# Splitting expert weights in six small pieces, one a tile, and rounding attention weights in eighteen small steps

## The edit

A load of six tiles is split in six pieces, one behind each tile: two halves of the columns of each half of fc, then two halves of pj's tiles. A load of four tiles is split in four. The rounding of the second attention's weights moves to loads 1 to 5 and is done in eighteen steps: a maximum for each of eight rows of blocks, the scale, its reciprocal, and for each row two instructions (scale and clip above; clip below and add the constant that rounds). The constant is taken off again where ScalarE copies the transposed weights. Counts of semaphores follow.

```diff
+        def pieces(load):
+            if LOAD_TILES[load] == T0:
+                return [("fc", 0, 0, 3), ("fc", 0, 3, 6), ("fc", 1, 0, 3), ("fc", 1, 3, 6), ("pj", None, 0, 3), ("pj", None, 3, 6)]
+            return [("fc", 0, 0, 4), ("fc", 1, 0, 4), ("pj", None, 0, 2), ("pj", None, 2, 4)]
+        WHOLE_AT = [(load, j) for load in range(1, 5) for j in range(4)] + [(5, 0), (5, 1)]
...
             def load0(n):
-                sp.wait_ge(w_lo_done[n % 2], 4 * (n // 2))
+                sp.wait_ge(w_lo_done[n % 2], split_lo(n - 2))
...
-                        act.activation(w_qkv_t[:, kc, 0:4 * DC], PB[3 + kc][0:DC, 0:4 * DC], ACT.Copy).then_inc(wint_t_ready, 1)
+                        act.activation(w_qkv_t[:, kc, 0:4 * DC], PB[3 + kc][0:DC, 0:4 * DC], ACT.Copy, bias=-MAGIC).then_inc(wint_t_ready, 1)
...
             def weights_hi(load, piece):
-                s, w = load % 2, LOAD_TILES[load]
+                s = load % 2
+                kind, kc, first, end = pieces(load)[piece]
                 act.wait_ge(raw_in[s], 32 * (load // 2 + 1))
-                if piece < 2:
-                    ins = act.activation(fc_hi[:, s, piece, 0:w * HT], fc_raw[:, s, piece, 0:w * HT], ACT.Copy)
+                if kind == "fc":
+                    cols = slice(first * HT, end * HT)
+                    act.activation(fc_hi[:, s, kc, cols], fc_raw[:, s, kc, cols], ACT.Copy).then_inc(w_hi_done[s], 1)
                 else:
-                    ins = act.activation(pj_parts[:, s, 0:w, 0:D], pj_raw[:, s, 0:w, :], ACT.Copy)
-                ins.then_inc(w_hi_done[s], 1)
+                    act.activation(pj_parts[:, s, first:end, 0:D], pj_raw[:, s, first:end, :], ACT.Copy).then_inc(
+                        w_hi_done[s], 1)
...
-                    if j <= 2 and load + 1 < LOADS:
-                        if j == 2 and load > E0 * y:
+                    if load + 1 < LOADS and j < len(pieces(load + 1)):
+                        if j == entry_pieces(load + 1) and load > E0 * y:
                             dve.wait_ge(pj_mm[y], tiles_to(y, load - 1))
                         weights_lo(load + 1, j)
-                    if y == 0 and j >= 3 and load <= 2:
-                        whole_weights(3 * load + j - 3)
+                    if y == 0 and (load, j) in WHOLE_AT:
+                        whole_weights(WHOLE_AT.index((load, j)))
...
-                if piece < 2:
-                    settle(dve.tensor_reduce(wq_amax[:, part], wq_raw[:, part], X, ALU.max, apply_absolute_value=True))
-                elif piece == 2:
+                if piece < 8:
+                    settle(dve.tensor_reduce(wq_amax[:, piece:piece + 1], wq_raw[:, piece], X, ALU.max,
+                                             apply_absolute_value=True))
+                elif piece == 8:
                     settle(dve.tensor_scalar(wq_scale[:], wq_amax[:], 1.0 / 127.0, SMIN, ALU.mult, ALU.max))
-                elif piece == 3:
+                elif piece == 9:
                     settle(dve.reciprocal(wq_inv[:], wq_scale[:]))
-                elif piece < 6:
-                    settle(dve.tensor_tensor(wq_int[:, part], wq_raw[:, part],
-                                             wq_inv[:, part].unsqueeze(2).broadcast_to([DC, 4, D]), ALU.mult))
-                elif piece == 6:
-                    settle(dve.tensor_scalar(wq_int[:], wq_int[:], MAGIC, MAGIC, ALU.add, ALU.subtract))
-                elif piece == 7:
-                    dve.tensor_scalar(wq_int[:], wq_int[:], -128.0, 127.0, ALU.max, ALU.min).then_inc(wint_ready, 1)
+                else:
+                    k = piece - 10
+                    then(dve.tensor_scalar(wq_int[:, k], wq_raw[:, k], wq_inv[:, k:k + 1], 127.0, ALU.mult, ALU.min))
+                    dve.tensor_scalar(wq_int[:, k], wq_int[:, k], -128.0, MAGIC, ALU.max, ALU.add).then_inc(wint_ready, 1)
...
             layernorm(1)
             split_x(1, E0)
             route(0, E0, 2, comb0)
-            weights_lo(0, 2)
+            weights_lo(0, 4)
+            weights_lo(0, 5)
             ffn(0, E0)
```

More of the change, by code:

```diff
@@ L439, in tiles_to, with entry_pieces, split_hi, split_lo @@
             return sum(LOAD_TILES[E0 * y:load + 1])
+        def pieces(load):
+            if LOAD_TILES[load] == T0:
+                return [("fc", 0, 0, 3), ("fc", 0, 3, 6), ("fc", 1, 0, 3), ("fc", 1, 3, 6), ("pj", None, 0, 3), ("pj", None, 3, 6)]
+            return [("fc", 0, 0, 4), ("fc", 1, 0, 4), ("pj", None, 0, 2), ("pj", None, 2, 4)]
+        def entry_pieces(load):
+            return sum(kind == "fc" for kind, *_ in pieces(load))
+        def split_hi(load, piece):
+            return sum(len(pieces(n)) for n in range(load % 2, load, 2)) + piece + 1
+        def split_lo(load):
+            return sum(2 * len(pieces(n)) - entry_pieces(n) for n in range(load % 2, load + 1, 2))
+        def entry_lo(load):
+            return split_lo(load) - 2 * (len(pieces(load)) - entry_pieces(load))
+        WHOLE_AT = [(load, j) for load in range(1, 5) for j in range(4)] + [(5, 0), (5, 1)]
         K_HEADS_ACT = (4, 5)
@@ L472, in load0 @@
             def load0(n):
-                sp.wait_ge(w_lo_done[n % 2], 4 * (n // 2))
+                sp.wait_ge(w_lo_done[n % 2], split_lo(n - 2))
                 load(n % 2, t["fc0"][n], t["pj0"][n], T0)
             def load1(n):
-                sp.wait_ge(w_lo_done[n % 2], 4 * ((E0 + n) // 2))
+                sp.wait_ge(w_lo_done[n % 2], split_lo(E0 + n - 2))
                 if n == 1:
@@ L628, in entry @@
                     if kind == "h" and tiles[x].j == 0:
-                        pe.wait_ge(w_lo_done[tiles[x].slot], 4 * (tiles[x].load // 2) + 2)
+                        pe.wait_ge(w_lo_done[tiles[x].slot], entry_lo(tiles[x].load))
                     for n in range(2):
@@ L651, in project @@
                     if j == 0:
-                        pe.wait_ge(w_lo_done[s], 4 * (tiles[x].load // 2 + 1))
+                        pe.wait_ge(w_lo_done[s], split_lo(tiles[x].load))
                     for n in range(2):
@@ L770, in _ @@
             turn_back(0)
-            pe.wait_ge(wint_ready, 1)
+            pe.wait_ge(wint_ready, 8)
             turn_weights(0)
@@ L1008, in turned_weights @@
                     if hr == 0:
-                        act.activation(w_qkv_t[:, kc, 0:4 * DC], PB[3 + kc][0:DC, 0:4 * DC], ACT.Copy).then_inc(wint_t_ready, 1)
+                        act.activation(w_qkv_t[:, kc, 0:4 * DC], PB[3 + kc][0:DC, 0:4 * DC], ACT.Copy, bias=-MAGIC).then_inc(wint_t_ready, 1)
                     else:
-                        act.activation(w_qkv_t[:, kc, 4 * DC:6 * DC], PB[5 + kc][0:DC, 0:2 * DC], ACT.Copy).then_inc(act_done, 1)
-                        act.activation(w_proj_t[:, kc, :], PB[5 + kc][0:DC, 2 * DC:4 * DC], ACT.Copy).then_inc(wint_t_ready, 1)
+                        act.activation(w_qkv_t[:, kc, 4 * DC:6 * DC], PB[5 + kc][0:DC, 0:2 * DC], ACT.Copy, bias=-MAGIC).then_inc(act_done, 1)
+                        act.activation(w_proj_t[:, kc, :], PB[5 + kc][0:DC, 2 * DC:4 * DC], ACT.Copy, bias=-MAGIC).then_inc(wint_t_ready, 1)
             def weights_hi(load, piece):
-                s, w = load % 2, LOAD_TILES[load]
+                s = load % 2
+                kind, kc, first, end = pieces(load)[piece]
                 act.wait_ge(raw_in[s], 32 * (load // 2 + 1))
-                if piece < 2:
-                    ins = act.activation(fc_hi[:, s, piece, 0:w * HT], fc_raw[:, s, piece, 0:w * HT], ACT.Copy)
-                else:
-                    ins = act.activation(pj_parts[:, s, 0:w, 0:D], pj_raw[:, s, 0:w, :], ACT.Copy)
-                ins.then_inc(w_hi_done[s], 1)
+                if kind == "fc":
+                    cols = slice(first * HT, end * HT)
+                    act.activation(fc_hi[:, s, kc, cols], fc_raw[:, s, kc, cols], ACT.Copy).then_inc(w_hi_done[s], 1)
+                else:
+                    act.activation(pj_parts[:, s, first:end, 0:D], pj_raw[:, s, first:end, :], ACT.Copy).then_inc(
+                        w_hi_done[s], 1)
             def ffn(y):
@@ L1086, in _ @@
                     if 2 * j + n in (0, 1):
-                        weights_hi(0, n)
+                        weights_hi(0, 2 * n)
+                        weights_hi(0, 2 * n + 1)
             for n in range(2):
@@ L1100, in _ @@
                                cls_cols(o0[:, j].rearrange("p b s -> p (b s)")), ACT.Copy).then_inc(o0_act, 1)
-            weights_hi(0, 2)
+            weights_hi(0, 4)
+            weights_hi(0, 5)
             layernorm(1)
@@ L1149, in _ @@
                 if n == 0:
-                    act.wait_ge(w_lo_done[0], 4 * (E0 // 2 + 1))
-                    act.wait_ge(w_lo_done[1], 4 * (E0 // 2))
+                    act.wait_ge(w_lo_done[0], split_lo(E0))
+                    act.wait_ge(w_lo_done[1], split_lo(E0 - 1))
                 act.activation(v1_flat[:, 4 * n:4 * n + 4, :].rearrange("p b (h d) -> p b h d", h=NH), whole,
@@ L1338, in weights_lo @@
```

(36 more changed lines are left out.)

## What the kernel has to compute

```python
# first expert layer: 8 experts of width 768, two per token
h = jnp.einsum('btc,che->bthe', x, wf)      # all experts, then those chosen
h = jax.nn.gelu(h, approximate=True)
o = jnp.einsum('bthk,hce->btcke', h, wp)    # weighted by top_p and summed

# second attention: weights rounded to 8 bits, a scale per output channel
def fq_weight(w, bits=8):
    amax = jnp.max(jnp.abs(w), axis=1, keepdims=True)
    scale = jnp.maximum(amax / 127, 1e-08)
    q = jnp.clip(round(w / scale), -128, 127)
    return q * scale
```

## Baseline

| | |
|---|---|
| time, median of 3 | 341.9 us (341.59 to 342.23) |
| profiled execution | 344.13 us, span 342.3 us |
| PE busy | 290.1 us (85%) |
| DVE busy | 258.6 us (76%) |
| ACT busy | 207.2 us (61%) |
| chain that ended last, by engine | PE 50%, DVE 31%, ACT 12%, issue 4% |
| weight rounding, DVE, mean | 942 ns (reduction, x2), 949 ns (multiplication, x2), 949 and 951 ns (whole tile, one each), two more under 200 ns |

### Its profile

How to read it: one execution, slowest core, us unless ns; L and a number is a source line. 1 busy time by engine, 2 the same in 40 slices (tenths; PEclk the granted TensorE clock), 3 DMA queues, 4 the chain that set the end, 5 groups by cost and what they waited for, 6 DMA issues and landing times.

```text
span 342.3 us, 6186 instructions
## 1 busy us (share of the span) xinstructions
PE 290.1 (85%) x2351; PEld 263.4 (77%) x2351; DVE 258.6 (76%) x719; ACT 207.2 (61%) x489; POOL 14.2 (4%) x39
## 2 busy tenths in 40 slices
PE   8999989898989999999978307199877889999991
PEld 7979658898988999999967205068655479999991
DVE  1355767879888888889766899889858679888851
ACT  1063466575666867768738498687032777777750
POOL 0530000000000000000010001400000000000000
PEclk9999989999999999999999855589899999999997
DMA  7980016415050531200000000002400035542401
GB/s 249 317 265 1 2 19 234 166 33 190 5 192 2 192 113 53 107 3 0 2 0 2 0 2 2 0 0 67 149 3 0 0 99 171 159 156 90 96 0 47
DMA packets 10572, 27.28 MB, mean 80 GB/s; under 512 B 1368, under 2 KB 2216, under 8 KB 10544
## 3 DMA queue, kind: packets, MB, share of 16 engines
q1 hardware_dynamic: 10096, 26.20, 23.3%
q0 software_dynamic: 448, 0.70, 0.7%
HBM read 26.44 MB, written 0.45 MB: 79 GB/s over the span
## 4 chain that ended last, share of the span: by engine, by line
PE 50%; DVE 31%; ACT 12%; issue 4%; DMA 1%; DVEq 0%; ACTq 0%
PE bank L601 21%; PE bank L660 7%; PE bank L581 5%; ACT hid_hi L1043 4%; PE bank L699 4%; PE bank L645 3%; PE bank L643 3%; DVE hidden_area L1363 3%; DVE fc_lo L1344 2%; PE bank L571 2%; ACT fc_hi L1019 2%; DVE hid_lo L1368 2%; DVE pj_parts L1347 2%; ACT pj_parts L1021 1%; DVE bn L1264 1%
## 5 line engine op out<-in xcount | busy, mean ns | idle before, releaser
L1043 ACT ACTIVATE hid_hi<-hidden_area 128x260 fp32r<-128x260 f32 x144 | 55.6, 422 | 45.5 <-DVE hidden_area L1363 44.5
L601 PE MATMUL bank<-hid_hi,pj_parts 128*128 128x260 f32 x288 | 76.9, 288 | 4.9 <-DVE hid_lo L1368 4.9
L1368 DVE TENSOR_TENSOR hid_lo<-hidden_area,hid_hi 128x260 fp32r<-128x260 f32 x144 | 56.3, 427 | 10.1 <-ACT hid_hi L1043 1.1
L601 PEld LDWEIGHTS bank<-hid_hi,pj_parts 128*128 128x128 f32 x288 | 54.1, 188 | 6.7 <-DVE hid_lo L1368 6.0
L1036 ACT ACTIVATE hidden_area<-bank 128x260 f32<-128x260 f32 x144 | 48.3, 376 | 5.8 <-PE bank L645 5.3
L601 PE MATMUL bank<-xt_hi,fc_hi 128*128 128x260 f32 x144 | 41.9, 291 | 1.6 <-ACT hidden_area L1034 1.3
L645 PE MATMUL bank<-xt_lo,fc_lo 128*128 128x260 f32 x144 | 41.6, 289 | 0.0
L571 PE MATMUL bank<-zeros 128*128 128x260 bf16 x239 | 34.2, 296 | 8.6 <-ACT hidden_area L1175 6.7
L601 PE MATMUL bank<-xt_lo,fc_hi 128*128 128x260 f32 x144 | 40.9, 284 | 0.0
L643 PE MATMUL bank<-xt_lo,fc_hi 128*128 128x260 f32 x144 | 40.9, 284 | 0.0
L601 PE MATMUL bank<-xt_hi,fc_lo 128*128 128x260 f32 x144 | 40.8, 283 | 0.0
(11 more groups left out here) (296 smaller groups left out, 545.7 us busy)
## 6 DMA issues: line engine op xcount, KB each, us to landing
raw_area<-fc_dram SPq DMA_DIRECT2D x8, 768.0 KB, 4.4
raw_area<-pj_dram SPq DMA_DIRECT2D x8, 576.0 KB, 5.4
xn<-comb_dram SPq DMA_DIRECT2D x12, 260.0 KB, 3.2
raw_area<-fc_dram SPq DMA_DIRECT2D x6, 512.0 KB, 4.0
embed_area<-embed_in_dram SPq DMA_DIRECT2D x8, 352.0 KB, 6.1
hidden_area<-comb_dram SPq DMA_DIRECT2D x9, 260.0 KB, 3.2
raw_area<-pj_dram SPq DMA_DIRECT2D x6, 384.0 KB, 4.3
score_area<-w_l_dram SPq DMA_DIRECT2D x1, 576.0 KB, 8.9
```

The costliest lines, as they stand in the source:

```text
L601: mm = pe.matmul(out, lhs[a], rhs[b], start=start and n == 0, stop=stop and n == 2, skip_group_check=True)
L1043: act.activation(hid_hi[:, x % 3, tok], hid_w[:, x % 2, tok], ACT.Copy).then_inc(hid_hi_ready[y], 1)
L1368: dve.tensor_tensor(hid_lo[:, x % 3, tok], hid_w[:, x % 2, tok], hid_hi[:, x % 3, tok].bitcast(F32), ALU.subtract).then_inc(hid_lo_ready[y ...
```

## Forecast, written ahead of the run

VectorE and ScalarE's chain was taken to bound the first expert layer, then TensorE: 4.3 us stall less 1 us left is 3.3 us won, less 0.2 us for small pieces, forecast 338.7 us, 8 times in 10 between 337.3 and 340.9.

## Timing with the edit

Change in run time: -1.3%.

The changed kernel took 338.44 us (337.44 to 338.80) where the kernel before took 342.06 us in the same comparison: ratio 0.987, 95% interval 0.9846 to 0.9895. Two later comparisons gave 338.47 against 342.72 us (0.9872) and 338.05 against 342.61 us (0.9873). So about 1.3%; the medians lie 3.6, 4.3 and 4.6 us apart.

A forecast was written before the change was run, and what follows sets the result against it.

The forecast's parts named there:

- That TensorE loses time in the first three experts alone, for hid_lo: First expert layer: TensorE waits 4.3 us for hid_lo, about three experts at 1.6 us too many.
- That splitting takes away idle time of VectorE, about 1.3 us an expert, at the price of more instructions: First expert layer, VectorE: half-size pieces end most of 1.3 us idle; net 0.3 to 0.7 us saved an expert.
- That the new rounding is harmless because it is spread over five experts: First expert layer: eighteen steps over experts 1 to 5, about 1.2 us each, giving 14.8 us against TensorE's 14.4.
- That 1 us of 4.3 us of stall stays: First expert layer: of TensorE's 4.3 us wait for hid_lo, 1 us is left, so 3.3 us won.
- That the small pieces in front of the layer cost 0.2 us: Ahead of the first expert layer, where load 0 is split: small pieces cost 0.2 us.
- The strongest way to end slower, five experts of 15.7 us each: First expert layer: small instructions and dependent steps cost more, 6.5 us over TensorE, about 343.9 us; chance of slower 0.06.
- The sums: Whole kernel: 3.3 us won less 0.2 us gives 338.7 us; the slower end about 343.9 us.

The follow-up runs named there:

- e0: The kernel before, unchanged, run once more for a second trace: 342.08 us.

## Review

### Why the prediction was right

The main cause: VectorE no longer waits for ScalarE before it splits the next expert's weights. The waits of that kind that the trace lists were 9.5 us in the first expert layer and are 1.3 us in the changed kernel, and the layer, which was held up by VectorE's and ScalarE's chain rather than by TensorE, went from 118.4 to 114.1 us. The time went from 342.06 to 338.44 us; 338.7 us was forecast. The mechanism was the one forecast; that the sum came so near is partly luck: the stall of before (forecast 4.3 us, in fact 6.8 us) and the stall left over (forecast 1 us, in fact 2.5 us) were both too small.

- *That TensorE loses time in the first three experts alone, for hid_lo:* right in the main. There an expert took 16.03 us on the chain of waits, against 14.48 us of TensorE's own work (14.4 us was forecast). By the starts of TensorE's projections the loss is 2.2, 1.5, 1.7 and 1.4 us in the first four experts and nothing after. The second expert layer kept its length (55.2 us), and no transfer that starts later is waited for in the layer.
- *That splitting takes away idle time of VectorE, about 1.3 us an expert, at the price of more instructions:* right, and shown apart from size. An expert without rounding takes 14.25 us of VectorE's chain with large pieces and 13.78 us with small ones; 14.1 and 13.6 us were forecast. With the small pieces alone, and the rounding as before, the kernel took 339.04 us against 342.72 us, and the layer 114.8 us: 3.6 of its 4.3 us. With the large pieces kept and VectorE's part done one tile later, so that ScalarE's piece lies ready, the layer was 114.0 us, as with the whole change. The price was as worked out: two instructions of 384 columns take 1118 ns (2 times 559) against 959 ns. The Trainium skill's page "Perfetto Trace Analysis", section "Optimizing Scalar/DVE Operations", says that breaking up instructions may help where ScalarE and VectorE cause bubbles elsewhere without being saturated. The 3.6 us agree. The one-tile shift adds that where the bubble is a wait between those two, another order does the same.
- *That the new rounding is harmless because it is spread over five experts:* half right. It is not a gain in itself: with the large pieces and the eighteen steps alone the kernel took 344.05 us against 342.72 us. The eight old steps, one in each of the eight experts, took 339.92 against 342.61 us. What counts is the sum per expert: with 1.37 us of rounding instructions an expert is 1.0 us longer, with 2.26 us about 2.0 us, with small pieces (from 13.78 us) and with large ones (from 14.25 us) alike.
- *That 1 us of 4.3 us of stall stays:* both figures were too small, and the errors partly cancelled. 4.3 us was the sum of the waits that the view lists from 60 us on; for the whole layer it lists 4.9 us, and short delays not at all. The whole stall is 6.8 us, from the layer's 118.4 us against 111.6 us in the version with the large pieces one tile late and the old rounding steps one an expert, where the trace lists no wait of TensorE from 54 to 162 us. The first expert alone loses 2.2 us, which begin before 60 us: TensorE's first three tiles take 2.90, 2.86 and 3.65 us there, against 2.41 us later. These are the tiles with the large pieces; with the eighteen steps alone, and so no rounding in this expert, it still loses 2.1 us. Of the whole stall 2.5 us stay. The rounding was taken as 1.2 us in each of five experts, but the eighteen steps are uneven: four of the two-instruction steps in one expert make 2.0 us, and that expert takes 15.82 us. Difference forecast 3.3 us, measured 4.3 us in the layer.
- *That the small pieces in front of the layer cost 0.2 us:* not seen. The point from which the chain leads into the layer (VectorE's shift) lies at 38.48 and 38.80 us in two traces of before, at 37.96, 38.64 and 37.96 us in three of after, a scatter larger than the term. From there to the first projection of hid_lo it is 13.94 us in the kernel before and 13.95 us in the changed one, where the clock does not drop.
- *The strongest way to end slower, five experts of 15.7 us each:* one expert came to that (15.82 us), the others with rounding stayed at 14.8 to 14.9 us.
- *The sums:* 341.9 less 3.3 plus 0.2 is 338.8 us, not 338.7; and 2.2 us more than before would be 344.1 us for the slower end, not 343.9. Both slips are small beside the 4.3 us won.

The order in which VectorE does its part leaves more to win than the size: large pieces with VectorE's part one tile late, and the old eight rounding steps one an expert, took 335.52 us, where the kernel before took 342.61 us and the changed kernel 338.05 us in the same comparison. The first expert layer then runs at TensorE's pace (831 matmuls in 100 us, against 782 before and 814 in the changed kernel).

### What to carry to other kernels

Where one engine makes the first half of a job and another the second, and both serve a third, look for the idle time of the second just before its half: do that half one step later before cutting the job in pieces, which pays a fixed cost for each. Side work in such a loop is to be counted per period against the free time of that period, and spread over all of them; making it of smaller instructions did not help here. The first period needs a look of its own: here the large pieces in its first tiles cost 2.1 us even where its sum (14.27 us) was below TensorE's pace (14.48 us). Count what the bottleneck engine starts per stretch rather than its busy share, which was 10.00 of 10 us in a stretch with 78 matmuls in place of 86.

### What the runs showed of the hardware

TensorE's granted clock was lower at the entrance of the layer in some executions and not in others of the same kernel. From 46 to 50 us two traces of the kernel before:

```profile
46.00:50.00 4.00, 2.89 (x18) 2.18 (x18) 3.14 (x21) 2.86 (x6) 0.00 (x0) 0.78 0.00 0
```

and, in the second (e0):

```profile
46.00:50.00 4.00, 2.88 (x23) 2.36 (x22) 2.85 (x18) 3.37 (x8) 0.00 (x0) 1.00 0.01 2
```

Behind a 1.1 us wait of TensorE and five small matmuls, the chain has the next three matmuls at 0.95 us in the first trace and at 0.56 us in the second. From 49 to 50 us the granted clock is 0.50 in the first, which is the level of 1.2 GHz, and 1.00 in the second, 2.4 GHz. TensorE's instructions before are the same in both, and so is the wait (1.11 and 1.12 us). The drop was in 4 of 14 traces (0.74 to 0.78 in that stretch), in one of three of the changed kernel too. From VectorE's shift to the first projection of hid_lo these four take 15.4 to 15.5 us and the other ten 13.9 to 14.0 us, so the drop makes some 1.5 us of the scatter between executions, and of the gap between the first two spans. What decides whether it comes is open. The Trainium skill's page "TensorE: Matmul & The Clock Gate", section "What's actually happening", says of the rise of the clock at a kernel's start that its point varies from run to run. What the traces here show is a fall in mid-kernel that is there in one execution and missing in another.
